# Token-mixing recurrence of an audio tower: channel-major operands 768 columns wide in place of 1024

**Profiler page.** One profiled execution on the slowest core, in us unless ns is written; L12 is line 12 of the kernel. 1 busy time (PEld: TensorE's weight loads), 2 busy tenths in 40 slices (PEclk: granted clock), 3 DMA queues, 4 the chain that ended last, 5 costly groups with the idle time before them and its releaser, 6 DMA issues.

```text
span 1874.4 us, 32916 instructions
## 1 busy us (share of the span) xinstructions
PE 1605.6 (86%) x10537; PEld 1209.6 (65%) x10537; DVE 1455.7 (78%) x2783; ACT 1200.0 (64%) x3205; POOL 766.8 (41%) x743
## 2 busy tenths in 40 slices
PE   4368999889889889889899979672899999999976
PEld 2245666556556656556566656552799999999976
DVE  4777889779778788788788863333799989999896
ACT  1236777777777777777777866551666666666643
POOL 0111142432342342342342431222477777777774
PEclk7789999999999999999989988755999999999988
DMA  4000010110110110110110100063577666766662
GB/s 114 26 26 18 18 49 26 41 49 25 40 48 25 40 48 25 37 51 15 42 50 15 40 24 10 33 220 102 144 176 171 156 156 165 181 159 158 156 163 58
DMA packets 121801, 145.36 MB, mean 78 GB/s; under 512 B 21009, under 2 KB 100354, under 8 KB 121730
## 3 DMA queue, kind: packets, MB, share of 16 engines
q1 hardware_dynamic: 92368, 113.00, 20.0%
q0 software_dynamic: 26592, 29.92, 8.6%
q10 hardware_dynamic: 2770, 1.56, 0.3%
HBM read 92.74 MB, written 46.77 MB: 74 GB/s over the span
## 4 chain that ended last, share of the span: by engine, by line
PE 71%; ACT 11%; DVE 7%; issue 4%; another core or an unknown queue 3%; DMA 1%; POOL 1%; SPq 0%; POOLq 0%; ACTq 0%; DVEq 0%
PE ps L884 12%; PE ps L897 8%; PE ps L666 7%; PE ps L551 5%; PE ps L653 4%; PE ps L899 4%; PE ps L741 4%; PE ps L538 4%; PE ps L687 3%; PE ps L757 3%; PE ps L658 3%; ACT probs L1038 3%; PE ps L770 2%; PE ps L555 2%
## 5 line engine op out<-in xcount | busy, mean ns | idle before, releaser
L1277 POOL DMA_INDIRECT out<-ey,etoken x142 | 252.7, 1780 | 143.4 <-DVE ey L1775 54.3
L1038 ACT ACTIVATE probs<-ps,nmax 128x128 f32<-128x128 f32 x768 | 270.9, 386 | 40.8 <-DVE nmax L1500 38.0
L897 PE MATMUL ps<-w_hl,h_hi 128*128 128x384 f32 x852 | 255.9, 370 | 15.1 <-DVE ey L1775 15.1
L1150 ACT ACTIVATE h_full<-ps,eb 128x512 f32<-128x512 f32 (+1 forms) x234 | 158.7, 678 | 147.8 <-PE ps L884 147.8
L1500 DVE TENSOR_REDUCE nmax<-ps 128x6 f32<-128x768 f32 x128 | 121.8, 954 | 168.3 <-PE ps L741 116.2
L899 PE MATMUL ps<-w_hl,h_lo 128*128 128x192 f32 x852 | 216.8, 254 | 0.0
L897 PEld LDWEIGHTS ps<-w_hl,h_hi 128*128 128x128 f32 x852 | 164.5, 193 | 16.3 <-issue 15.6
L1038 ACT ACTIVATION_READ_ACCUMULATOR probs<-ps,nmax 128x1 f32 x768 | 174.0, 227 | 0.0
L1267 POOL TENSOR_TENSOR w_lo<-w_raw,w_hi 128x1536 fp32r<-128x1536 f32 x39 | 157.1, 4028 | 39.9 <-ACT w_hi L1130 39.9
L1201 POOL TENSOR_SCALAR shiftR<-mvR 128x4 f32<-128x4 f32 x16 | 26.8, 1676 | 349.7 <-DVE mvR L1534 349.7
L899 PEld LDWEIGHTS ps<-w_hl,h_lo 128*128 128x128 f32 x852 | 167.4, 197 | 0.0
(11 more groups left out here) (274 smaller groups left out, 3778.4 us busy)
## 6 DMA issues: line engine op xcount, KB each, us to landing
w_raw<-in_L_ffn_w SPq DMA_DIRECT2D x39, 576.0 KB, 4.9
ex<-expert_rows_in SPq DMA_DIRECT2D x32, 528.0 KB
w_raw<-in_L_ffn_w SPq DMA_DIRECT2D x39, 384.0 KB
w_raw<-in_L_ffn_w SPq DMA_DIRECT2D x78, 192.0 KB
xt<-in_x SPq DMA_DIRECT2D x16, 768.0 KB, 4.5
expert_rows_in<-xt SPq DMA_DIRECT2D x17, 528.0 KB
hA_kept<-hA SPq DMA_DIRECT2D x16, 384.0 KB
out<-resC SPq DMA_DIRECT2D x16, 384.0 KB, 2.6
```

The costliest lines, as they stand in the source:

```text
L897: nc.tensor.matmul(ps[:, 4 + s, 0:2 * C], h_hi[b][:, m, q], w2_hl[b][:, m, :], start=(m == 0), stop=False)
L1038: last = nc.scalar.activation(probs[:, t % 2, HJ * c + j, :], ps[:, 4 + j, c * P:(c + 1) * P], ACT.Exp, bias=nmax[:, t, j, c:c + 1], accum ...
L1150: nc.scalar.activation(h_full[:, m, 0:n], ps[:, m % 4, 0:n], ACT.Gelu, bias=eb1[u][:, m:m + 1])
L1277: nc.gpsimd.indirect_dma_start(total, bass.IndirectOffsetOnAxis(ap=etoken[u][:, s:s + 1], axis=0), ey[b][:, s, :], None, bounds_check=NB * ...
```

**Timings so far.**

| what | before |
|---|---|
| time, median of 3 runs (lowest, highest) | 1830.15 us (1821.39, 1833.47) |
| span of the profiled execution | 1874.4 us |
| TensorE busy over the span | 1605.6 us (86%) |
| VectorE busy over the span | 1455.7 us (78%) |
| ScalarE busy over the span | 1200.0 us (64%) |
| TensorE, VectorE, ScalarE busy from 600 to 670 us | 63.88, 58.78, 52.91 us |
| granted TensorE clock from 600 to 670 us | 0.98 |

**Computes.**

```python
xx = jnp.pad(x, ((0, 0), (1, 0), (0, 0)))[:, :-1, :]
xk = x * time_mix_k + xx * (1.0 - time_mix_k)     # the same for xv, xr
k = jnp.einsum('btc,oc->bto', xk, Wk)             # the same for v, r
sr = jax.nn.sigmoid(r)
def step(carry, kv):
    p, q, o = carry
    kt, vt = kv
    no = jnp.maximum(o, u + kt)
    A, Bc = jnp.exp(o - no), jnp.exp(u + kt - no)
    y = (A * p + Bc * vt) / (A * q + Bc)
    no2 = jnp.maximum(w + o, kt)
    A2, B2 = jnp.exp(w + o - no2), jnp.exp(kt - no2)
    return (A2 * p + B2 * vt, A2 * q + B2, no2), y
y = wkv(time_decay, time_first, k, v)             # a scan of step over the positions
return jnp.einsum('btc,oc->bto', sr * y, Wo)
h = h + attn(layernorm(h))
```

**Change tried.** The first 128 channels keep their block of 512 columns. The last 64 channels of the four sequences get 256 columns: sequences 0 and 1 in partitions 0 to 63, sequences 2 and 3 in partitions 64 to 127. All operands of the recurrence are 768 columns wide. A projection takes seven matrix products of 256 columns in place of four of 512; for the last one there is a weight with the 64x64 block twice on its diagonal. The layer norm writes the first 128 and the last 64 channels with separate operations, so that six transposes in place of eight follow. There are four more weight loads at the start.

```diff
+    SEG, M = G + G // 2, N + N // 2
+    SIDES = ((slice(0, G), slice(0, N)), (slice(G, SEG), slice(N, M)))
...
+        def compact(bank):
+            return ps[:, bank:bank + 2, :].rearrange("p b n -> p (b n)")[:, 2 * N - M:2 * N]
...
-            def channels_out(bank, w, rhs):
-                for m in range(KC):
-                    nc.tensor.matmul(ps[:, bank + m, :], w[:, m, m * CL:m * CL + P], rhs[:, m * N:(m + 1) * N],
-                                     start=True, stop=False)
-                for m in range(KC):
-                    k = 1 - m
-                    last = nc.tensor.matmul(ps[:, bank + m, :], w[rest(m), k, m * CL:m * CL + P],
-                                            rhs[rest(m), k * N:(k + 1) * N], start=False, stop=True)
+            def transposes_paired(src, bank):
+                out = compact(bank)
+                for s in range(SEG):
+                    last = nc.tensor.transpose(out[:, s * T:(s + 1) * T], src[:, s * T:(s + 1) * T], ident[:, :])
...
+            def side(n):
+                return slice(CL * n, CL * n + CL)
+            def channels_out(bank, w, w_diag, rhs):
+                out, half = compact(bank), N // 2
+                for n in range(2):
+                    nc.tensor.matmul(out[:, n * half:(n + 1) * half], w[:, 0, 0:P], rhs[:, n * half:(n + 1) * half],
+                                     start=True, stop=False)
+                for n in range(2):
+                    nc.tensor.matmul(out[side(n), N:M], w[:, 0, P:C], rhs[:, n * half:(n + 1) * half],
+                                     start=False, stop=False)
+                for n in range(2):
+                    nc.tensor.matmul(out[:, n * half:(n + 1) * half], w[side(n), 1, 0:P], rhs[side(n), N:M],
+                                     start=False, stop=(n == 0))
+                return nc.tensor.matmul(out[:, N:M], w_diag[:, :], rhs[:, N:M], start=False, stop=True)
...
+            def a_out(g):
+                act.wait_ge(S["a_rstd"], g + 1)
+                normalise(lambda t: hnA[:, t * T:(t + 1) * T], lambda t: hA[:, t, 0:P], rstdA, shiftA, range(G))
+                normalise(lambda t: hnA[:, N + t % 2 * T + t // 2 * CL:N + t % 2 * T + (t // 2 + 1) * CL],
+                          lambda t: hA[:, t, P:C], rstdA, shiftA, range(G)).then_inc(S["a_hn"], 1)
...
-                nc.scalar.activation(tanh_r[:, :].rearrange("p (k n) -> p k n", k=KC), two(0, P, N),
-                                     ACT.Tanh, scale=0.5).then_inc(S["tanh_r_ready"], 1)
+                nc.scalar.activation(tanh_r[:, :], compact(0), ACT.Tanh, scale=0.5).then_inc(S["tanh_r_ready"], 1)
...
-                if ga is not None: ln_out(ga, "a", hnA, hA, rstdA, shiftA)
+                if ga is not None: a_out(ga)
...
                 for mix, dst, name in ((4, xr, "xr_ready"), (2, xk, "xk_ready"), (3, xv, "xv_ready")):
-                    for k in range(KC):
+                    for k, (segs, cols) in enumerate(SIDES):
                         last = nc.vector.scalar_tensor_tensor(
-                            dst[:, k * N:(k + 1) * N].rearrange("p (g t) -> p g t", t=T),
-                            diff[:, k * G:(k + 1) * G, :], chan[:, mix, k:k + 1],
-                            hTA[:, k * G:(k + 1) * G, 0:T], ALU.mult, ALU.add)
+                            dst[:, cols].rearrange("p (g t) -> p g t", t=T), diff[:, segs, :],
+                            chan[:, mix, k:k + 1], hTA[:, segs, 0:T], ALU.mult, ALU.add)
```

More of the change, by code:

```diff
@@ L106, in build_tower @@
         w_k = sg("w_k", [P, KC, C])
+        w_k_diag = sg("w_k_diag", [P, P])
         w_v = sg("w_v", [P, KC, C])
+        w_v_diag = sg("w_v_diag", [P, P])
         w_r = sg("w_r", [P, KC, C])
+        w_r_diag = sg("w_r_diag", [P, P])
         w_o = sg("w_o", [P, KC, C])
         chan = sg("chan", [P, 5, KC])
-        decay = sg("decay", [P, KC * G, T])
+        decay = sg("decay", [P, SEG, T])
         w_up = sg("w_up", [P, KC, F])
@@ L129, in build_tower @@
         hA_kept = sg("hA_kept", [P, G, C])
-        hnA = sg("hnA", [P, G, C])
+        hnA = sg("hnA", [P, M])
         statsA = sg("statsA", [P, G, 6])
@@ L134, in build_tower @@
         shiftA = sg("shiftA", [P, G])
[L135 to L142, removed]
+        hTA = sg("hTA", [P, SEG, T + 1])
+        tanh_r = sg("tanh_r", [P, M])
+        o_s = sg("o_s", [P, 1 + M])
+        p_s = sg("p_s", [P, 1 + M])
+        q_s = sg("q_s", [P, 1 + M])
+        sy = sg("sy", [P, M])
+        buf = [sg(f"wkv{n}", [P, KC * N if n == 4 else M]) for n in range(6)]
         def flat(n):
@@ L155, in build_tower @@
         tanh_d = buf[5][:, 0:G * C].rearrange("p (t c) -> p t c", c=C)
-        k_s = sg("k_s", [P, KC * N])
-        v_c = sg("v_c", [P, KC * N])
+        k_s = sg("k_s", [P, M])
+        v_c = sg("v_c", [P, M])
         hB = sg("hB", [P, G, C])
@@ L296, in build_tower @@
         e_bias = [ctx.enter_context(nc.semaphore(f"e_bias{b}")) for b in range(LB)]
-        N_LOADS, SP_LOADS = 38, 29
+        N_LOADS, SP_LOADS = 42, 33
         W1_LOADS, BIAS_LOADS = 3, 2
@@ L382, in chunked, with paired @@
             return [(w[:, 0], ap[0:P]), (w[:, 1], ap[CL:C])]
+        def paired(w, ap):
+            return [(w[:, 0], ap[0:P]), (w[0:CL, 1], ap[P:C]), (w[CL:P, 1], ap[P:C])]
+        def compact(bank):
+            return ps[:, bank:bank + 2, :].rearrange("p b n -> p (b n)")[:, 2 * N - M:2 * N]
         def row(ap):
@@ L394, in _ @@
             loads = [
[L395 to L398, removed]
+                *paired(w_r, a["L0_attn_WrT"]),
+                *paired(w_k, a["L0_attn_WkT"]),
+                *paired(w_v, a["L0_attn_WvT"]),
+                *paired(w_o, a["L0_attn_WoT"]),
             ]
@@ L405, in _ @@
                 (chan[half:P, :, 0], a["L0_chan"][0:P - half, :, 1]),
-                (chan[0:half - CL, :, 1], a["L0_chan"][CL:half, :, 0]),
-                (chan[half - CL:P, :, 1], a["L0_chan"][:, :, 1]),
+                (chan[0:CL, :, 1], a["L0_chan"][P - half:half, :, 1]),
+                (chan[CL:P, :, 1], a["L0_chan"][P - half:half, :, 1]),
             ]
@@ L547, in rest @@
                 return slice(CL * (1 - n), CL * (1 - n) + CL)
-            def channels_out(bank, w, rhs):
-                for m in range(KC):
-                    nc.tensor.matmul(ps[:, bank + m, :], w[:, m, m * CL:m * CL + P], rhs[:, m * N:(m + 1) * N],
-                                     start=True, stop=False)
-                for m in range(KC):
-                    k = 1 - m
-                    last = nc.tensor.matmul(ps[:, bank + m, :], w[rest(m), k, m * CL:m * CL + P],
-                                            rhs[rest(m), k * N:(k + 1) * N], start=False, stop=True)
-                return last
             def tokens_out(bank, xT, w):
@@ L573, in tokens_out, with tokens_paired, o @@
                     last = nc.tensor.matmul(o(n, t), x(n, t, 1 - n)[rest(n)], w[rest(n), 1 - n, :],
+                                            start=False, stop=(t == 1))
+                return last
+            def transposes_paired(src, bank):
+                out = compact(bank)
+                for s in range(SEG):
+                    last = nc.tensor.transpose(out[:, s * T:(s + 1) * T], src[:, s * T:(s + 1) * T], ident[:, :])
+                return last
+            def side(n):
[12 more added lines that the diff above has]
+                return nc.tensor.matmul(out[:, N:M], w_diag[:, :], rhs[:, N:M], start=False, stop=True)
+            def tokens_paired(bank, xT, w):
+                tiles = [(n, t) for t in range(2) for n in range(2)]
+                def o(n, t):
+                    return ps[:, bank + n, t * C:(t + 1) * C]
+                for n, t in tiles:
+                    at = (2 * n + t) * T
+                    nc.tensor.matmul(o(n, t), xT[:, at:at + T], w[:, 0, :], start=(t == 0), stop=False)
+                for n, t in tiles:
+                    at = N + t * T
+                    last = nc.tensor.matmul(o(n, t), xT[side(n), at:at + T], w[side(n), 1, :],
                                             start=False, stop=(t == 1))
@@ L601, in a_hidden @@
                     pe.wait_ge(S["hB_ready"], g)
-                transposes(hnA, 0).then_inc(S["a_hT_psum"], 1)
+                transposes_paired(hnA, 0).then_inc(S["a_hT_psum"], 1)
             def a_r(g):
@@ L610, in a_r @@
                 pe.wait_ge(S["xr_ready"], g + 1)
-                channels_out(0, w_r, xr).then_inc(S["r_psum"], 1)
+                channels_out(0, w_r, w_r_diag, xr).then_inc(S["r_psum"], 1)
             def a_k(g):
@@ L615, in a_k @@
                 pe.wait_ge(S["tanh_r_ready"], g + 1)
-                channels_out(0, w_k, xk).then_inc(S["k_psum"], 1)
+                channels_out(0, w_k, w_k_diag, xk).then_inc(S["k_psum"], 1)
             def a_v(g):
@@ L620, in a_v @@
                 pe.wait_ge(S["k_ready"], g + 1)
-                channels_out(0, w_v, xv).then_inc(S["v_psum"], 1)
```

(43 more changed lines are left out.)

**Effect.** New time over old: 0.9906, so faster.

The changed kernel takes 1809.08 us (median of 8 runs, 1798.92 to 1820.27), the kernel before 1828.49 us (8 runs, 1821.21 to 1833.47). The ratio is 0.9906, with a 95% interval of 0.9885 to 0.9927: 17 to 19 us less, where 37 us were forecast.

The account below looks back on a forecast made before the run. The prediction took the loop as bound by TensorE: about 2.5 us saved a round, 40 us over 16 rounds, less a few microseconds once, left 37 us, so 1793 us, between 1763 and 1826.

Parts of the forecast that it names:

- the extra loads and zeroed blocks: Once, outside the loop: zeroing the diagonal blocks and the extra loads cost a few microseconds.
- The projections: Three per loop round: each falls from 1.98 + 1.13 us to 2.63 us, saving 1.4 us a round.
- The rival to the forecast: Projections: narrower products expose weight loads, with longer normalisation adding 1.5 us a round, 1855 us; slower had chance 0.10.
- The transposes: Loop round: six transposes in place of eight save TensorE about 0.3 us.
- The wait for the first mix: Loop round: TensorE's 0.56 us wait goes, as the difference and the mix ahead shrink by a quarter.
- The tanh copy: Loop round: the 1.02 us copy, for which TensorE waits before the next projection, gives 0.25 us.
- The 5.00 us stop: Loop round: the tanh copy's 5.00 us wait ahead of it, unexplained and left as it is.
- VectorE off the path: Loop: VectorE loses the most work, 1024 columns becoming 768, but most is off the path through its idle time.
- The longer normalisation: Four operations become eight, costing ScalarE at most 2.2 us, expected to fit its idle time around the query copies.

**Why the prediction was half right.**

The direction was right and the size wrong: 37 us were forecast and 17 to 19 us measured (ratio 0.9906). In one trace of each kernel (1821.0 and 1802.4 us) the 18.6 us come about like this. The work up to the first tanh copy takes 2.5 us longer, about the few microseconds that were put for the extra loads and zeroed blocks. The three rounds of the loop while its pipeline fills take 13.8 us less together. The twelve full rounds behind them, which stood for 30 of the 40 us that the forecast's sum had for the loop, take only 7.0 us less. The rest is 0.4 us shorter. That half of the forecast came out is in part luck, as most of it came in rounds and by an engine that the forecast didn't count.

**The main cause: in a full round TensorE's path became only 1.20 us shorter, and falls of its clock took half of that back.** A round whose granted clock is 1.00 throughout went from 65.56 to 64.36 us, where 2.5 us were forecast. The mean over the twelve rounds went from 67.10 to 66.51 us, which is 0.59 us: rounds in which the granted clock falls to 0.50 last 66 to 69 us, and the changed kernel has ten such falls in the twelve rounds in place of eight. Most of the gain that was measured, 13.8 of the 18.6 us, came from the three rounds while the pipeline fills.

**The projections, the failed step.** The prediction put each at 3.11 us before and 2.63 us after, so 1.4 us a round. Along TensorE's instructions a projection took 2.97 us before and 2.80 to 2.91 us after: about 0.4 us a round in all. Both ends were off. The 3.11 us added two rows of the timeline whose ends overlap what follows; the start of the next work tells the length. The Trainium skill, in the section "Tensor Engine Instruction (MATMUL, LD_WEIGHTS)" of "Perfetto Trace Analysis", says that a matmul's end in the profile is an estimate; the trace agrees, as the rows add up to 3.11 us while the next work starts after 2.97 us. And the new pieces were longer than their share of columns: 1.06 us for the two full products (0.99 put), 0.58 and 0.63 us for the pairs (0.57 each), 0.63 us for the diagonal product (0.50). One more product of 256 columns, put next to the diagonal one in its shape, cost 0.43 us, so about 0.2 us of the 0.63 us come with the change of shape; the new projection has four groups of products of one shape each, the old one had two. The rival to the forecast, weight loads that the narrower products no longer hide, came true in so far: where the shape changes, the load of the new weights and the product on them start together (655.49 and 655.50 us in the trace), while within the group of full products a load starts about 0.2 us ahead of its product. That the load makes the 0.2 us wasn't tested by itself. That the path there is TensorE's was right: one more product of 256 columns in each projection made the undisturbed round 1.29 us longer.

**The transposes, 0.3 us.** Nothing came of it. They end 0.2 us sooner, and TensorE then waits 0.28 us for ScalarE's exponentials, where it hadn't waited before.

**The wait for the first mix, 0.56 us.** Right within about 0.1 us; TensorE reaches the first projection 0.45 us sooner there. With the difference and the mixes alone at 1024 columns again the undisturbed round grew by 0.52 us.

**The tanh copy, 0.25 us.** Nothing came of it in the full rounds. TensorE has other work between the two projections and goes from that to the second without a wait in both kernels. The 5.00 us stop, which the prediction couldn't explain, was that of one execution; a second trace shows 0.89 us there.

**A wait that was left out, 0.2 us.** Ahead of the router's transposes TensorE waited about 0.4 us for ScalarE's normalised rows, and in the changed kernel 0.1 us. ScalarE's passes over the recurrence ahead of them are narrower too. That these set the earlier start wasn't tried alone. This wait, the projections and the first mix make 1.0 of the 1.20 us.

**VectorE off the path.** Right in the full rounds, wrong while the pipeline fills: the first of the three rounds follows VectorE, and became 7.5 us shorter for 6.7 us less of its work. With VectorE's passes at 1024 columns again (mixes left narrow) the undisturbed round stayed at 64.35 us, but the three first rounds gave 10.5 of their 13.8 us back and the ratio rose to 0.9976. So most of the measured gain hangs on VectorE's lighter work, by a way that the prediction left out; in the second of these rounds part of it may be the clock, which was 0.85 before, 0.90 with the change and 0.81 with the wide passes. The longer normalisation was taken to cost nothing; the full rounds show no wait behind it, but it wasn't tried alone.

**The clock, left out altogether.** Ahead of the first projection TensorE waits 0.66, 0.28 and 1.11 us within 6 us, and in some rounds the granted clock then is 0.50 (1.2 GHz) for 6.8 or 10.2 us; such a fall makes a round of the changed kernel about 3 to 3.7 us longer. The change shortened the work around these waits and left the longest of them as it was. With nothing but two products of zeros put into the 1.11 us wait, the twelve rounds lost all these late falls, went from 66.51 to 64.76 us on average, and the kernel took 1784.73 us, ratio 0.9785. That is about the 37 us that were forecast, for another reason. The Trainium skill describes such a swing for another kernel in "TensorE: Matmul & The Clock Gate", in the section "A second HAM failure mode: psum-queue depth-cycling": short idle times between groups of matmuls let the clock go back and forth between its two levels, and the cost is paid between the groups. The trace agrees on the levels, with 1.00 and 0.50 as the only ones; the time is lost here in the products behind the waits, as the two full products of a projection took 2.01 us at half clock (587.64 to 589.65) in place of 1.06 us.

Open: why falls come in some rounds and not in others of equal work, and why the kernel with wide mixes, which kept all these waits and had another of 0.65 us, showed one fall in twelve rounds. A product of zeros that made the round nearly as long (65.01 against 64.88 us) left seven falls, so a length near it isn't enough. Two of the changed kernel's six late falls begin ahead of the 1.11 us wait, so it isn't their only cause. Whether the two products of zeros would have done as much for the kernel before wasn't tried.

**What to carry to other kernels.**

Read the length of a piece of TensorE's work from where the next piece starts, and look at undisturbed rounds one by one: a mean over rounds mixes the path with the clock. Before shortening TensorE's work, look at its short waits; filling one with useless products was worth more here (1.2% on top of the change) than the whole change (0.9%). And ask of each engine in which rounds it is the slow one: the rounds in which a pipeline fills can be bound by another engine than the rest.

**What was not expected of the hardware.**

The granted clock of TensorE fell from 1.00 to 0.50 ten times in twelve full rounds of the changed kernel, in which TensorE was busy for 61 of 64 us (at full clock) and never waited longer than 1.11 us at a time. More work made a kernel faster: mixes at 1024 columns in place of 768 took the ratio from 0.9906 to 0.9812. A second kind of fall begins 33.4 to 34.5 us into the round, behind the router's sixteen products of 8 columns; it costs about 1.65 us, and with the 1.11 us wait filled three such falls were still there. That these products set it off wasn't tested. And a product that stands alone in its shape took 0.63 us, where one more of the same shape next to it cost 0.43 us.
